# Reordering the side work of a fused attention and FP4 feed-forward block, and feeding the output bias as a 97th contraction row

**Profile.** One profiled execution on the slowest core, in us unless ns is written; L12 is line 12 of the kernel. 1 busy time (PEld: TensorE's weight loads), 2 busy tenths in 40 slices (PEclk: granted clock), 3 DMA queues, 4 the chain that ended last, 5 costly groups with the idle time before them and its releaser, 6 DMA issues.

```text
span 1212.6 us, 22506 instructions
## 1 busy us (share of the span) xinstructions
PE 1081.3 (89%) x5385; PEld 387.2 (32%) x5385; DVE 870.8 (72%) x1209; ACT 713.1 (59%) x1385; POOL 626.9 (52%) x928
## 2 busy tenths in 40 slices
PE   2579998988989889998889989898898989999997
PEld 1123233333333333333333333333333333333332
DVE  5988796866859759596677956678676877878630
ACT  0016575755647556575556756566565756667693
POOL 4433556372554726456274653727446373755353
PEclk8569898988979889798899988799888999999998
DMA  6110101111011110111001011110101101010000
GB/s 210 50 53 14 52 28 49 39 30 50 14 50 37 39 41 19 45 36 50 31 28 53 23 49 39 33 45 25 51 28 44 40 27 55 25 50 25 10 13 28
DMA packets 37021, 49.35 MB, mean 41 GB/s; under 512 B 16512, under 2 KB 23552, under 8 KB 36864
## 3 DMA queue, kind: packets, MB, share of 16 engines
q1 hardware_dynamic: 34704, 43.63, 10.9%
q10 hardware_dynamic: 2160, 3.93, 0.9%
HBM read 33.66 MB, written 12.58 MB: 38 GB/s over the span
## 4 chain that ended last, share of the span: by engine, by line
PE 56%; POOL 16%; issue 11%; DVE 9%; DMA 2%; POOLq 2%; ACT 2%; SPq 1%; DVEq 1%; ACTq 0%
PE cps L567 15%; PE scT L555 14%; PE sc L542 13%; DVE negm L770 4%; PE misc L532 4%; PE misc L507 3%; POOL qs L927 3%; PE misc L515 2%; POOL qp L922 2%; POOL qs L939 2%; DVE gt L800 2%; POOLq L303 2%; POOL xn L956 1%; POOL xn L958 1%; POOL kres L927 1%
## 5 line engine op out<-in xcount | busy, mean ns | idle before, releaser
L770 DVE TENSOR_REDUCE negm<-sc 128x2 f32<-128x1024 f32 x512 | 609.9, 1213 | 224.1 <-PE sc L542 219.4
L675 ACT ACTIVATE probs<-scT 128x512 f32<-128x512 f32 x960 | 525.8, 594 | 283.7 <-PE scT L555 268.5
L542 PE MATMUL sc<-K,Q 72*128 72x512 bf16 x1024 | 380.0, 416 | 31.4 <-DMA K<-k_scr 18.2
L555 PE MATMUL scT<-Q,K 75*128 75x512 bf16 x960 | 391.2, 410 | 16.7 <-issue 16.7
L567 PE MATMUL cps<-probs,V 128*32 128x512 f32 x2048 | 294.0, 649 | 0.5 <-ACT probs L675 0.5
L555 PEld LDWEIGHTS scT<-Q,K 75*128 75x128 bf16 x960 | 98.2, 102 | 281.7 <-ACT probs L675 147.1
L542 PEld LDWEIGHTS sc<-K,Q 72*128 72x128 bf16 x1024 | 102.9, 103 | 161.0 <-issue 56.6
L956 POOL TENSOR_TENSOR hh<-hh,hmag 128x704 f32<-128x704 f32 x32 | 53.5, 1673 | 136.9 <-DVE hmag L731 136.7
L952 POOL TENSOR_TENSOR xn<-xn,xst 128x512 f32<-128x512 f32 x16 | 16.9, 1059 | 135.5 <-DVE xst L847 135.5
L644 ACT COPY mrow<-misc 48x128 bf16<-48x128 bf16 x64 | 16.6, 259 | 113.5 <-PE misc L470 97.2
L567 PEld LDWEIGHTS cps<-probs,V 128*32 128x32 f32 x2048 | 41.6, 111 | 112.9 <-ACT probs L675 99.7
(11 more groups left out here) (114 smaller groups left out, 1098.3 us busy)
## 6 DMA issues: line engine op xcount, KB each, us to landing
Q<-q_scr SPq DMA_DIRECT2D x64, 288.0 KB
q_scr<-qp SPq DMA_DIRECT2D x48, 128.0 KB
K<-k_scr SPq DMA_DIRECT2D x96, 48.0 KB
rep<-d_scr SPq DMA_DIRECT2D x16, 256.0 KB, 3.3
out<-ob SPq DMA_DIRECT2D x16, 256.0 KB, 2.0
x_all<-x ACTq DMA_DIRECT2D x15, 256.0 KB, 8.1
k_scr<-kp SPq DMA_DIRECT2D x48, 32.0 KB
Q<-mrow SPq DMA_DIRECT2D x64, 12.0 KB
```

The lines of the kernel that those rows point to most:

```text
L542: nc.tensor.matmul(sc[:, q % NS, :], Q[0:KC, par, h, t * P:t * P + P], K[0:KC, par, h // GH, :], start=True, stop=True).then_inc(s_sc, 1)
L555: nc.tensor.matmul(transposed(b, e), K[0:KM, par, g, c * P:c * P + P], Q[0:KM, par, GH * g + j, :], start=True, stop=True).then_inc(s_scT, 1)
L675: nc.scalar.activation(probs[:, e % NP, :], transposed(b, e), ACT.Exp, scale=SCALE).then_inc(s_exp, 1)
L770: nc.vector.tensor_reduce(negm[:, g, col:col + 2], sc[:, q % NS:q % NS + 2, :], AX.X, ALU.max, negate=True).then_inc(s_max, 1)
```

**Starting point.**

- median of 3 runs: 1211.75 us (1210.75 to 1214.01)
- the profiled execution: 1214.34 us, span 1212.6 us
- PE busy: 1081.3 us (89%)
- DVE busy: 870.8 us (72%)
- ACT busy: 713.1 us (59%)
- POOL busy: 626.9 us (52%)
- mean granted PE clock: 0.897
- chain that ended last: PE 56%, POOL 16%, issue 11%, DVE 9%

**Task.**

```python
xn = _layernorm(x, axis=-1)
# attention
q = (xn @ Wq.T + bq).reshape(b, t, H, HD)
k = (xn @ Wk.T + bk).reshape(b, t, HKV, HD)
v = (xn @ Wv.T + bv).reshape(b, t, HKV, HD)
q = q * cos + rotate_half(q) * sin
k = k * cos + rotate_half(k) * sin
scores = einsum('bthd,bshd->btsh', q, repeat(k)) * scale
probs = softmax(scores, axis=2)
attn = einsum('btsh,bshd->bthd', probs, repeat(v)).reshape(b, t, DIM) @ Wo.T + bo
# feed-forward: fp4_linear quantises both operands in blocks of 16 (scale = max|.|/6)
h = silu(fp4_linear(xn, w_gate)) * fp4_linear(xn, w_up)
out = x + attn + fp4_linear(h, w_down)
```

**Change tried.** The change permutes POOL's program, the DMA queue's (SP), some of DVE's side work and the slots of units. On POOL, the rounding of x and `divide_context` move behind the split of the next block's first maxima; the splits of k and q move ahead. The units xnT, k, q, qrot and v move two or three slots ahead, `mT` 3 from slot 9 to 17, and `mT` 0 of the next block from 19 to 21. The output bias is no longer added to x on POOL: it becomes row 96 of the third slice of the down projection's weights, against a row of ones in `hT`, and DVE adds x itself.

```diff
@@ -42,6 +42,7 @@
 TT = S // P
 FF = 352
 FCH = [(0, 128), (128, 128), (256, 96)]
+BROW = 96
 QB = 16
 NPROD = 9
 KC = NPROD * HD
@@ -67,10 +68,10 @@
 
 
 UNITS = {0: ("xqT", 0, 0), 2: ("gate", 0, 0), 4: ("up", 0, 0), 5: ("mT", 0, 2),
-         6: ("gate", 0, 1), 8: ("up", 0, 1), 9: ("mT", 0, 3), 10: ("xnT", 2, 0), 11: ("k", 2, 0),
-         12: ("gate", 0, 2), 13: ("q", 2, 0), 14: ("up", 0, 2), 15: ("qrot", 2, 0),
-         16: ("gate", 0, 3), 17: ("v", 2, 0), 18: ("up", 0, 3), 19: ("mT", 1, 0),
-         20: ("hT", -1, 0), 22: ("hT", -1, 1), 24: ("hT", -1, 2),
+         6: ("gate", 0, 1), 7: ("xnT", 2, 0), 8: ("up", 0, 1), 9: ("k", 2, 0), 11: ("q", 2, 0),
+         12: ("gate", 0, 2), 13: ("qrot", 2, 0), 14: ("up", 0, 2), 15: ("v", 2, 0),
+         16: ("gate", 0, 3), 17: ("mT", 0, 3), 18: ("up", 0, 3), 20: ("hT", -1, 0),
+         21: ("mT", 1, 0), 22: ("hT", -1, 1), 24: ("hT", -1, 2),
          28: ("outT", -1, 0), 29: ("out", -1, 0), 31: ("mT", 1, 1)}
 DOWN = (25, 26, 27)
 
@@ -110,7 +111,7 @@
     return ("mT", i, 1) if not isinstance(i, int) or i < NB else ("out", i - 2, 0)
 
 
-def block_kernel(nc, x, wqT, wqrT, wkkT, wvT, woT, bq2, bk2, bv_rows, bo_rows, ctx_rows, w_ffn,
+def block_kernel(nc, x, wqT, wqrT, wkkT, wvT, woT, bq2, bk2, bv_rows, bo_row, ctx_rows, w_ffn,
                  rope_q, rope_k, eye, q_scr, k_scr, d_scr, out):
     ctx = ExitStack()
     with ctx:
@@ -139,7 +140,6 @@
         bqs = sb("bqs", [P, 2])
         bks = sb("bks", [P, 2])
         bv = sb("bv", [P, TT, 32])
-        bo = sb("bo", [P, D])
         rq = sb("rq", [P, 2, S])
         rk = sb("rk", [P, 2, P])
         WC = 6 * P + FF
@@ -190,7 +190,6 @@
         hmag = sb("hmag", [P, TT, FF])
         hst = sb("hst", [P, 4, TT * FF // QB])
         hT = sb("hT", [P, 3, S])
-        xb = sb("xb", [P, TT, D])
         oT = sb("oT", [P, S])
         ob = sb("ob", [P, S])
 
@@ -265,7 +264,6 @@
         s_hm = sem("h_magic")
         s_ht = sem("h_rounding")
         s_hq = sem("hq_ready")
-        s_xb = sem("residual_ready")
         s_out = sem("output_stored")
         s_held_sp = sem("waits_of_sync")
         s_held_pool = sem("waits_of_gpsimd")
@@ -360,10 +358,11 @@
                              (rq, rope_q), (wv, wvT), (bv, bv_rows)):
                 sp.dma_start(dst[:], src).then_inc(s_w, 16)
             sp.dma_start(wf[:], w_ffn).then_inc(s_wf, 16)
-            for dst, src in ((wo, woT), (bo, bo_rows), (rows, ctx_rows)):
-                sp.dma_start(dst[:], src).then_inc(s_wlate, 16)
-
-            held(sp, s_ones, 6)
+            for dst, src in ((wo[:], woT), (rows[:], ctx_rows),
+                             (wdT[BROW:BROW + 1, 2, :], bo_row)):
+                sp.dma_start(dst, src).then_inc(s_wlate, 16)
+
+            held(sp, s_ones, 7)
 
             def load_max(b, par, g):
 
@@ -398,28 +397,28 @@
             def body(i, par, st):
                 if "O" in st:
                     gather_sums(sp, i - 1, 1)
-
+                if "C" in st:
+                    load_max(i, par, 2)
+                if "O" in st:
                     held(sp, s_drec, i)
                     gate(sp, s_rep, 16 * (i - 1))
                     for gp in range(2):
                         sp.dma_start(d_scr[:, gp, :], drec[64 * gp:64 * gp + 64, :]).then_inc(s_dw, 16)
-                if "C" in st:
-                    load_max(i, par, 2)
-                if "O" in st:
                     held(sp, s_dw, 2 * 16 * i)
                     gate(sp, s_ctxn, i - 1)
                     sp.dma_start(rep[:, :], repeated(d_scr, 0, 16, S, S, inner=HD)).then_inc(s_rep, 16)
-                if "C" in st:
-                    load_max(i, par, 3)
                 if "A" in st:
-                    for g in range(KV):
-                        gate(sp, s_q[g], 16 * (i + 2))
                     for half in range(2):
                         gate(sp, s_k[half], 3 * 16 * (i + 2))
                     for j in range(3):
                         store_k(i + 2, j)
+                    for g in range(KV):
+                        gate(sp, s_q[g], 16 * (i + 2))
                     for j in range(3):
                         store_q(i + 2, j)
+                if "C" in st:
+                    load_max(i, par, 3)
+                if "A" in st:
                     load_q(i + 2, par, 0)
                     if "S" not in st:
                         load_q(i + 2, par, 1)
@@ -433,11 +432,11 @@
                     load_max(i + 1, 1 - par, 0)
                 if "A" in st:
                     load_q(i + 2, par, 2)
-                if "B" in st:
-                    load_max(i + 1, 1 - par, 1)
                 if "O" in st:
                     held(sp, taken["out"], i)
                     sp.dma_start(out[i - 1], ob[:, :]).then_inc(s_out, 16)
+                if "B" in st:
+                    load_max(i + 1, 1 - par, 1)
                 if "A" in st:
                     load_q(i + 2, par, 3)
                     load_k(i + 2, par, 1)
@@ -449,7 +448,7 @@
         @block.tensor
         def _(pe):
             pe.wait_ge(s_eye, 16)
-            pe.wait_ge(s_ones, 8)
+            pe.wait_ge(s_ones, 9)
 
             def transpose_weights():
 
@@ -527,7 +526,7 @@
 
             def down(b, c):
 
-                r, n = FCH[c]
+                n = BROW + 1 if c == 2 else FCH[c][1]
                 pe.wait_ge(taken["hT"], 3 * b + c + 1)
                 nc.tensor.matmul(misc[:, :], wdT[0:n, c, :], hT[0:n, c, :], start=c == 0, stop=False)
 
@@ -801,10 +800,9 @@
                                                    gs[:, k % 2, :], ALU.add,
                                                    ALU.mult).then_inc(s_u, 1)
                 else:
-                    dve.wait_ge(s_xb, b + 1)
                     gate(dve, s_out, 16 * b)
                     nc.vector.tensor_tensor(ob[:, :], misc[:, :],
-                                            xb[:, :, :].rearrange("p t c -> p (t c)"),
+                                            x_all[:, bass.ds(TT * b, TT), :].rearrange("p t c -> p (t c)"),
                                             ALU.add).then_inc(taken[kind], 1)
 
             def copy_context(b, gp):
@@ -874,7 +872,7 @@
                         take(us[n - 1])
                     if "S" in st and n == 3:
                         dve.wait_ge(s_w, 16 * 9)
-                        dve.wait_ge(s_ones, 6)
+                        dve.wait_ge(s_ones, 7)
                     if "S" in st and n in us and us[n][0] in BETWEEN:
                         first = REST.start + SOME * BETWEEN.index(us[n][0])
                         statistics(range(first, first + SOME), None)
@@ -883,15 +881,15 @@
                     if n == 5 and "O" in st:
                         invert_sums(i - 1)
                     if "B" in st:
-                        if n == 4:
+                        if n == 7:
                             input_scales(i + 1, 1 - par)
-                        if n == 8:
+                        if n == 14:
                             input_magic(i + 1, 1 - par)
                     if "F" in st:
-                        if n in (11, 22):
+                        if n in (11, 24):
                             hidden_scales(i, n // 16, par)
-                        if n in (15, 28):
-                            hidden_magic(i, n // 16, par)
+                        if n in (16, 28):
+                            hidden_magic(i, n // 20, par)
 
                 if "B" in st:
                     maximum(i + 1, SLOTS - 1)
@@ -905,15 +903,17 @@
 
             nc.gpsimd.memset(K[64:KM, :, :, :], 1.0).then_inc(s_ones, 1)
             pool.wait_ge(s_ones, 1)
+            nc.gpsimd.memset(hT[BROW:BROW + 1, 2, :], 1.0).then_inc(s_ones, 1)
+            pool.wait_ge(s_ones, 2)
             nc.gpsimd.memset(V[:], 0.0).then_inc(s_ones, 1)
-            held(pool, s_ones, 2)
+            held(pool, s_ones, 3)
             for g in range(KV):
                 c = 16 * (g % 2) + HD * (1 - g // 2)
                 nc.gpsimd.memset(V[:, :, :, g, c:c + 1], 1.0).then_inc(s_ones, 1)
             pool.wait_ge(s_eye, 16)
             nc.gpsimd.tensor_copy(identb[:, :], ident[:, :]).then_inc(s_ones, 1)
             nc.gpsimd.memset(mp[:, :, :], 0.0).then_inc(s_ones, 1)
-            pool.wait_ge(s_ones, 8)
+            pool.wait_ge(s_ones, 9)
 
             def split(src, res, parts, s_step, n, s_part):
 
@@ -993,13 +993,6 @@
                                                  vstage[:, :, HD * g:HD * g + HD])
                 last.then_inc(s_vp, 1)
 
-            def residual(b):
-
-                gate(pool, taken["out"], b)
-                nc.gpsimd.tensor_tensor(xb[:, :, :], x_all[:, bass.ds(TT * b, TT), :],
-                                        bo[:, :].unsqueeze(1).broadcast_to([P, TT, D]),
-                                        ALU.add).then_inc(s_xb, 1)
-
             def mask_context(b, gp):
 
                 held(pool, s_ctx, 2 * b + gp + 1)
@@ -1017,39 +1010,39 @@
```

(40 more changed lines are left out.)

**Forecast.** PE was taken to set the time. Removing 55 us of waits and 34 us of low clock, 89 us, and giving back 6 us to DVE waits: 1211.75 - 89 + 6 = 1129 us, range 1102 to 1162.

**Effect.** The edit saved 6.5% of the run time.

| | before | after |
|---|---|---|
| median | 1211.25 us (4 runs, 1203.27 to 1214.01) | 1131.05 us (4 runs, 1127.76 to 1134.40) |
| ratio, 95% interval | | 0.935 (0.930 to 0.940) |
| span of the profiled execution | 1212.6 us | 1128.8 us |
| PE busy | 1081.3 us (89%) | 1036.8 us (92%) |
| mean granted clock | 0.897 | 0.961 (0.939 to 0.964 in the four runs) |

A forecast was written before the change was run, and what follows sets the result against it.

The forecast's parts named there:

- The main cause: PE's transpose of the next block's first split maxima waits for POOL's late split: 3.9 us each, 14 x 3.9 = 55 us.
- 8.1 us won against a wait of 4 us: On POOL's split: an earlier split wins 4.6 us, the transpose's two later slots about 3.5 us, covering the 4 us.
- less slack for DVE at a shorter block: New short waits on DVE, which has less slack at a shorter block, give back about 6 us.
- The waits given back: New short waits on DVE, about 6 us in all, set against 55 us of PE waits for POOL that go.
- The clock: PE runs slower for about two windows after each split stall: 2.4 us a block, 14 x 2.4 = 34 us.
- The way to a slower kernel: Later `mT` 3 reaches the transposed scores late; PE stalls 5 us a block instead of 4: about 1227 us, slower chance 0.04.
- The bias row: In the down projection: costs PE nothing and takes one addition off POOL, which isn't on the path.

**Why the prediction was right, and where its terms were off.**

**The main cause was named rightly.** The prediction said that PE's one large wait inside a block, 3.9 us for POOL's split of the next block's first maxima, and the low clock behind it, would both go. Before, PE waited 57.6 us in 15 such waits, one a block; after, not at all, and the time fell from 1211.25 to 1131.05 us against 1129 us predicted. With only x's rounding and the context's division put back ahead of the split, and the transpose in its old slot, all the rest of the change kept, PE waited 79.0 us in 16 waits and the kernel took 1240.19 us, slower than before. The late split is the cause. The prediction had 8.1 us won against a wait of 4 us, which leaves POOL some 4 us early; it was 5.3 us early.

**Either half of the cure works alone, but neither gives the whole.** The prediction added both, POOL's order and the transpose two slots later. The split moved alone took the wait away and gave 1168.8 us; the slot moved alone left 10.0 us of it and gave 1151.64 us. What stopped both was a wait that PE's stall had hidden. DVE takes the second set of hidden block scales in slot n = 22 of its program, from POOL's last hidden product, in order ahead of PE's maxima. In the kernel before that product was done 2.4 us before DVE came; in the shorter block DVE stood for it 3.3 us with the split moved alone and 2.6 us with the slot moved alone. The prediction had this only as less slack for DVE at a shorter block, 6 us in all. With the split moved and that DVE step placed at n = 24, two edits in all, the kernel took 1107.69 us. The full change contains this cure too, beside others.

**The waits given back were undersized.** The prediction took 14 x 3.9 = 55 us of waits out and 6 us of new short waits on DVE in, 49 us net. PE's idle time fell by 39.3 us: the 57.6 us went, and 18.3 us came back. The waits for DVE's maxima grew from 12.0 to 28.4 us. Their source is one part of the change that the prediction did not weigh. It asked when the moved work is read, and not whether the engine that does it has room there: x's exponents went on DVE from n = 8 to n = 14, onto slots that already hold v's copy, h's exponents, the context's copy and a gate. DVE then ran 20 us without a gap in each block. With these exponents back at n = 8, x's scales back at n = 4 and POOL's quotient of x back at its old place, the waits in the steady part fell from 16.6 to 5.1 us and the time from 1131.05 to 1106.73 us. The three were put back together and are not told apart; DVE's stretch without a gap points to the exponents. By the ratios to the kernel before, 0.916 without this part and 0.935 with it, the full change holds about 100 us of gain and gives some 23 us back. And 0.916 is also the ratio of the two edits alone: the early q, k and v units, the DMA order and the bias row, together, show no gain beyond them.

**The clock was undersized as well.** The prediction took 2.4 us of low clock a block, 34 us, from two windows. PE's busy time for the same 5385 matmuls fell by 1081.3 - 1036.8 = 44.5 us, about 3.0 us for each of the 15 stalls. That is the net difference of two kernels, not the price of one stall. The two stalls that the prediction had read were among the cheapest. Behind the one that ended at 558.92 us the clock was 0.50 until 564, and behind the one at 634.81 it was back at 1.00 by 640; behind the one at 487.83, just as long, it was 0.50 until 499 (columns: stretch, length, busy PE, PEld, DVE, ACT, POOL; clock, DMA, GB/s):

```profile
487.00:490.00 3.00, 2.17 (x6) 0.92 (x7) 0.14 (x1) 1.42 (x3) 2.46 (x4) 0.50 0.15 44
496.00:499.00 3.00, 3.00 (x13) 1.40 (x15) 2.84 (x3) 1.73 (x4) 0.00 (x0) 0.50 0.19 79
```

From 660 to 696 us, where PE had no stall, it was 1.00 throughout. The Trainium skill, "TensorE: Matmul & The Clock Gate", Part 1, says of the clock that "the default state is throttled, and activity releases the throttle". The trace agrees with it.

Two errors of 10 us in opposite directions cancelled; that the sum came within 2 us is partly luck.

**The way to a slower kernel did not occur.** It was that the fourth row of maxima, whose load now queues behind the store of q, would reach the transposed scores late. In the kernel after PE has no wait for that row's load among its waits in the steady part.

**The bias row was rightly held to be off the path.** With the bias alone back on POOL the kernel took 1132.13 us, ratio 0.937 (0.931 to 0.942) against 0.935 (0.930 to 0.940).

**What to carry to other kernels.**

When a shared helper engine is late for the bound engine, move only the late piece, then read which in-order engine waits next; here one reordered piece and one step placed two slots later gave 1107.7 us, and a rewrite of four engines' orders 1131.05 us. Before moving side work, look at what the receiving slots hold already: the engine that feeds the bound one (DVE at 78% of the span) had no room in slots 14 to 17 of its program. And count a stall of the matrix engine at its idle time plus the low clock behind it, here 3.8 us plus about 3 us, read from more than two stalls, since it differs from one to the next.

**What the runs showed of the hardware that was not expected.**

A plain DVE operation took up to three times as long where POOL worked beside it. The exponents of x (128x512, DVE alone on its data) had a median of 0.41 us over 13 blocks in the kernel with the split moved and DVE's scales two slots later ("two edits" below), where POOL was idle at that time. In the kernel after they had a median of 1.18 us, beside POOL's subtraction for q. The timelines of both (kernel of two edits, then POOL in the kernel after):

```profile
552.72 0.41 DVE L727 TENSOR_SCALAR xmag<-xn 128x512 uint32<-128x512 uint32 x1
553.17 0.43 DVE L731 TENSOR_SCALAR xmag<-xmag 128x512 f32<-128x512 f32 x1
```

```profile
574.21 1.15 POOL L927 TENSOR_TENSOR qs<-qs,qp 128x512 f32<-128x512 f32 x1 [0.18 <-POOL qp L922]
575.56 0.62 POOL L922 TENSOR_SCALAR qp<-qs 128x512 bf16<-128x512 f32 x1 [0.20 <-POOL qs L927]
```

The DVE operation that began at 574.47 ended at 575.65, 0.29 us after POOL's. In the kernel with x's part taken back it took 1.11 us (552.06 to 553.17) beside a POOL product that ended at 552.88, again 0.29 us before it. It looks as if the operation was held until POOL was done. The Trainium skill, "GPSIMD Engine Reference", section 1 (Specifications), names SBUF interfaces shared with VectorE, with contention for DVE instructions in a 2-port mode or with two SBUF inputs. These durations agree with it, as far as the trace goes: the operation has one SBUF input, and its mode is not shown.

This explains little of what the full change gave back. Against the two edits its exponents cost DVE about 1.1 us a block more (1.18 + 0.78 against 0.41 + 0.43 us). But in the faster kernel with x's part taken back the exponents still had a median of 1.11 us (beside another POOL operation), the second operation 0.43 us, and DVE's busy time was only 3.5 us less (883.7 against 880.2 us). What that kernel won was mostly where the operations stood, not how long they took.

Short stalls did not always cost clock: of the stalls of DVE's making in the kernel after, the one of 1.21 us near 583 was followed by 1.00, the one of 1.33 us near 647 by 0.50. Of the six stalls of 1.32 to 1.34 us in this kernel three were followed by 0.50 and three by 1.00. What decides between them these runs do not show.
